# Comparisons over eight tiles, lower pieces in pairs, list and token turn one step earlier, and gates shared with ScalarE, in a mixture of experts

**Trace summary.** How to read it: one execution, slowest core, us unless ns; L and a number is a source line. 1 busy time by engine, 2 the same in 40 slices (tenths; PEclk the granted TensorE clock), 3 DMA queues, 4 the chain that set the end, 5 groups by cost and what they waited for, 6 DMA issues and landing times. The chain is left out here.

```text
span 1738.1 us, 43360 instructions
## 1 busy us (share of the span) xinstructions
PE 1680.3 (97%) x16939; PEld 949.5 (55%) x16939; DVE 1528.3 (88%) x2190; ACT 1287.9 (74%) x2435; POOL 224.9 (13%) x300
## 2 busy tenths in 40 slices
PE   8999999999999999999999999999999997599998
PEld 5645555555555555555555555555555586477777
DVE  5579999999999999999999999999999386678785
ACT  2327888888888888888888888888888824265554
POOL 0422012100010000001000000100000012134344
PEclk9999999999999999999999999999999996699999
DMA  8660443222222233223222233332220332234432
GB/s 267 205 181 20 96 102 46 39 41 42 52 52 41 45 52 50 39 41 65 42 39 39 41 54 52 59 48 40 42 39 12 110 116 72 75 109 105 130 69 37
DMA packets 95721, 122.00 MB, mean 70 GB/s; under 512 B 26124, under 2 KB 72780, under 8 KB 92412
## 3 DMA queue, kind: packets, MB, share of 16 engines
q1 hardware_dynamic: 86556, 109.23, 28.2%
q0 software_dynamic: 6144, 8.39, 2.9%
q10 hardware_dynamic: 2816, 1.61, 0.4%
HBM read 79.36 MB, written 38.54 MB: 68 GB/s over the span
## 5 line engine op out<-in xcount | busy, mean ns | idle before, releaser
L230 DVE TENSOR_REDUCE pmax<-ps 128x2 f32<-128x1024 f32 x1024 | 1192.0, 1216 | 53.5 <-PE ps L223 47.7
L1078 ACT ACTIVATE pt<-ps 128x512 f32<-128x512 f32 x2048 | 1079.0, 600 | 177.6 <-PE ps L584 157.4
L223 PE MATMUL ps<-kp,qp 48*128 48x512 f32 x2048 | 623.7, 460 | 3.0 <-DVE pmax L230 3.0
L1137 PE MATMUL ps<-pt,v_st 128*32 128x256 f32 (+1 forms) x10752 | 589.7, 335 | 0.8 <-ACT pt L1078 0.7
L584 PE MATMUL ps<-qp,kp 50*128 50x512 f32 x2048 | 560.6, 422 | 0.5 <-ACT pt L1078 0.5
L584 PEld LDWEIGHTS ps<-qp,kp 50*128 50x128 f32 x2048 | 293.0, 185 | 264.2 <-ACT pt L1078 262.3
L1137 PEld LDWEIGHTS ps<-pt,v_st 128*32 128x32 f32 x10752 | 266.3, 109 | 260.4 <-issue 187.8
L223 PEld LDWEIGHTS ps<-kp,qp 48*128 48x128 f32 x2048 | 245.9, 184 | 107.9 <-issue 89.0
L213 POOL CAST m_parts<-rowmax_t 128x32 fp32r<-128x32 f32 x64 | 13.4, 209 | 862.8 <-DVE rowmax_t L247 862.8
L446 ACT ACTIVATE pt<-ps,xb 128x512 fp32r<-128x512 f32 x32 | 21.8, 687 | 63.5 <-PE ps L613 55.8
L1520 POOL DMA_INDIRECT y<-contrib,scatter_at x32 | 55.9, 1747 | 98.4 <-DVE contrib L1652 82.7
(11 more groups left out here) (229 smaller groups left out, 1155.2 us busy)
## 6 DMA issues: line engine op xcount, KB each, us to landing
kp<-k_parts SPq DMA_DIRECT2D x186, 128.0 KB, 4.5
v_all<-L_ffn_w SPq DMA_DIRECT2D x16, 1024.0 KB, 5.5
qp<-q_parts SPq DMA_DIRECT2D x186, 64.0 KB, 4.0
k_parts<-pt SPq DMA_DIRECT2D x16, 512.0 KB, 3.3
q_parts<-pt SPq DMA_DIRECT2D x16, 512.0 KB, 2.9
o_rows<-o_sb SPq DMA_DIRECT2D x64, 128.0 KB, 3.4
sums_c<-o_rows SPq DMA_DIRECT2D x512, 0.5 KB
m_rows<-m_parts SPq DMA_DIRECT2D x256, 2.0 KB
```

The source lines that it names most:

```text
L223: last = nc.tensor.matmul(slot[:, half * CH:(half + 1) * CH], qp[rows, r, a * P:(a + 1) * P], kp[rows, r, c * CH:(c + 1) * CH], start=True ...
L230: v.reduce_max(pmax[:, u % 2, 2 * k:2 * k + 2], slot.rearrange("p (f t) -> p f t", f=2), AX.X).then_inc(groups_out, 1)
L1078: nc.scalar.activation(pt[:, s % PTS, half * CH:(half + 1) * CH], bank(n % SCORE_BANKS), ACT.Exp, scale=SCALE).then_inc(scores_out, 1)
L1137: last = mm(acc[32 * j:32 * (j + 1), first * QB:(first + many) * QB], v_st[:, h % NBUF, kt, :], probs[:, :, j * QB:(j + 1) * QB], start=kt ...
```

**Starting point.**

| | us |
|---|---|
| median of 3 runs | 1740.69 |
| lowest, highest | 1739.72, 1744.22 |
| profiled execution | 1739.92 |
| its span | 1738.1 |
| TensorE matmul busy in the span | 1680.3 |
| VectorE busy | 1528.3 |
| ScalarE busy | 1287.9 |
| GpSimd busy | 224.9 |
| expert stretch 1622.66 to 1650.33: length | 27.67 |
| in it: TensorE, VectorE, ScalarE, GpSimd busy | 26.37, 22.33, 15.89, 11.95 |

**Task.**

```python
G, idx = jax.lax.top_k(scores.T, K)          # 8 experts, K = 512 tokens each
toks = xf[idx]
h1 = relu(einsum('ekh,ehf->ekf', toks, w1) + b1[:, None, :])   # 256 -> 1024
eo = einsum('ekf,efh->ekh', h1, w2) + b2[:, None, :]           # 1024 -> 256
contrib = (eo * G[..., None]).reshape(-1, h)
y = zeros_like(xf).at[idx.reshape(-1)].add(contrib)
x = x + gb * y
```

**Change tried.**

- `make_one_hot` compares a group of eight tiles in one `tensor_tensor` with both inputs broadcast, in place of eight `tensor_scalar`; `lane` becomes bfloat16.
- The hidden buffers are laid out in two pairs, and the lower pieces 0 to 5 are made two tiles at a time; tiles 6 and 7 stay single.
- The fourth group of comparisons stands ahead of the first lower pieces; `take_list` on VectorE stands after tile 3 in place of tile 5, on ScalarE after tile 4 in place of 5, and `make_list` on TensorE after tile 5 in place of 6.
- The token turn stands after tile 4 of the second half in place of tile 5.
- The first half of the gates (`gb_tok` from the first batch's row) is written by ScalarE (`begin_gates`), the second half stays on VectorE.

```diff
@@ -1204,7 +1204,7 @@
             sel = sb2("sel", [P, E, NT], BF16)
             place_i = stage_b[:, 1, 0:E * NT].bitcast(I32).rearrange("p (e t) -> p e t", e=E)
             lane_i = stage_b[:, 1, 2 * E * NT:3 * E * NT].bitcast(I32).rearrange("p (e t) -> p e t", e=E)
-            lane = sb2("lane", [P, E, NT])
+            lane = sb2("lane", [P, E, NT], BF16)
             quarter = sb2("quarter", [P, E, NT], I32)
             score_e = stage_b[:, 1, E * NT:2 * E * NT].rearrange("p (e t) -> p e t", e=E)
             value = sb2("value", [P, E, NT, 5], BF16)
@@ -1472,11 +1472,11 @@
             tok_h = qp[:, 0:2, :].rearrange("p s (k t) -> p s k t", k=KD)
             tok_l = kp[:, 2, :].rearrange("p (s k t) -> p s k t", s=2, k=KD)
             spare = wog[:].rearrange("p b k d -> p (b k d)")
-            hid_f = [stage_b[:, 1, 0:CAP], stage_b[:, 1, CAP:2 * CAP], spare[:, 0:CAP], spare[:, CAP:2 * CAP]]
+            hid_f = [pair.rearrange("p (f t) -> p f t", f=2) for pair in (stage_b[:, 1, 0:2 * CAP], spare[:, 0:2 * CAP])]
             y_t = v_st[:].rearrange("p n k c -> p (n k c)")[:, 0:KD * CAP].rearrange("p (d t) -> p d t", d=KD)
             rows_in = [sem(f"rows_in{p}") for p in range(2)]
             gather_set, scatter_set, added = sem("gather_set"), sem("scatter_set"), sem("added")
-            gather_issued = sem("gather_issued")
+            gather_issued, second_made, gates_begun = sem("gather_issued"), sem("second_made"), sem("gates_begun")
             tok_turned, tok_out, hid_full, hid_out = sem("tok_turned"), sem("tok_out"), sem("hid_full"), sem("hid_out")
             tok_high, w2_high, w2_low = sem("tok_high"), sem("w2_high"), sem("w2_low")
             hid_high, hid_low = sem("hid_high"), sem("hid_low")
@@ -1550,6 +1550,14 @@
                         half = slice(d * P, (d + 1) * P)
                         nc.scalar.copy(w2_h[:, :, half], w2_sb[e % 2][:, :, half]).then_inc(w2_high, 1)
 
+                    def begin_gates(e):
+                        act.wait_ge(second_made, e + 1)
+                        if e > 0:
+                            act.wait_ge(contrib_ready, e * CC)
+                        for cc in range(CC):
+                            nc.scalar.activation(gb_tok[:, cc, :], mod_row[:, 0, 3, :], ACT.Copy,
+                                                 scale=second[:, 0, e, cc:cc + 1]).then_inc(gates_begun, 1)
+
                     def take_y(e, d):
                         act.wait_ge(yt_full, e * KD + d + 1)
                         if e > 0:
@@ -1562,11 +1570,12 @@
                         bias = b1_col[:, e * NF + f:e * NF + f + 1]
                         if e * NF + f >= HID_BUFS:
                             act.wait_ge(hid_low, e * NF + f + 1 - HID_BUFS)
-                        nc.scalar.activation(hid_f[f % HID_BUFS], bank(2 + f % 2), ACT.Relu, bias=bias).then_inc(hid_out, 1)
+                        nc.scalar.activation(hid_f[f // 2 % 2][:, f % 2, :], bank(2 + f % 2), ACT.Relu,
+                                             bias=bias).then_inc(hid_out, 1)
 
                     def take_hidden_high(e, f):
                         act.wait_ge(hid_out, e * NF + f + 3)
-                        nc.scalar.copy(hid_h[:, f, :], hid_f[f % HID_BUFS]).then_inc(hid_high, 1)
+                        nc.scalar.copy(hid_h[:, f, :], hid_f[f // 2 % 2][:, f % 2, :]).then_inc(hid_high, 1)
 
                     take_w2_high(0, 0)
                     take_list(0)
@@ -1579,12 +1588,14 @@
                             take_hidden(e, f)
                             if f > 0:
                                 take_hidden_high(e, f - 1)
-                            if f == 5 and e < last_e:
+                            if f == 4 and e < last_e:
                                 take_list(e + 1)
                         take_hidden_high(e, NF - 1)
                         if e == last_e:
+                            begin_gates(e)
                             break
                         take_w2_high(e, 1)
+                        begin_gates(e)
                         take_w1_high(act, e + 1)
                         take_y(e, 0)
                         take_w2_high(e + 1, 0)
@@ -1612,10 +1623,8 @@
 
                     def make_one_hot(n, g8):
                         dve.wait_ge(listed, n * 4 + (g8 + 1))
-                        for t in range(8):
-                            last = v.tensor_scalar(one_hot[:, g8 % 2, t, :], col_row[:], lane[:, n, g8 * 8 + t:g8 * 8 + t + 1],
-                                                   None, ALU.is_equal)
-                        last.then_inc(hot, 1)
+                        v.tensor_tensor(one_hot[:, g8 % 2], lane[:, n, g8 * 8:(g8 + 1) * 8].unsqueeze(2).broadcast_to([P, 8, P]),
+                                        col_row[:].unsqueeze(1).broadcast_to([P, 8, P]), ALU.is_equal).then_inc(hot, 1)
 
                     def take_list(n):
                         if n > 1:
@@ -1625,7 +1634,7 @@
                         v.tensor_copy(gather_at[:, n % 2, :], made[:, 0]).then_inc(gather_set, 1)
                         v.tensor_copy(gate[:, n, :], made[:, 1])
                         v.tensor_scalar(second[:, 0, n, :], made[:, 0], float(T), None, ALU.is_lt)
-                        v.tensor_scalar(second[:, 1, n, :], made[:, 0], float(T), None, ALU.is_ge)
+                        v.tensor_scalar(second[:, 1, n, :], made[:, 0], float(T), None, ALU.is_ge).then_inc(second_made, 1)
                         link(v.tensor_copy(token[:, n, :], made[:, 0]))
 
                     def set_scatter(e):
@@ -1634,12 +1643,8 @@
                         v.tensor_copy(scatter_at[:, e % 2, :], token[:, e, :]).then_inc(scatter_set, 1)
 
                     def spread_gates(e):
-                        if e > 0:
-                            dve.wait_ge(contrib_ready, e * CC)
                         for cc in range(CC):
-                            last = v.tensor_scalar(gb_tok[:, cc, :], mod_row[:, 0, 3, :], second[:, 0, e, cc:cc + 1], None, ALU.mult)
-                        link(last)
-                        for cc in range(CC):
+                            dve.wait_ge(gates_begun, e * CC + cc + 1)
                             last = v.scalar_tensor_tensor(gb_tok[:, cc, :], mod_row[:, 1, 3, :], second[:, 1, e, cc:cc + 1],
                                                           gb_tok[:, cc, :], ALU.mult, ALU.add)
                         link(last)
@@ -1658,10 +1663,10 @@
                         v.tensor_tensor(w2_l[:, :, half], w2_sb[e % 2][:, :, half], w2_h[:, :, half].bitcast(F32),
                                         ALU.subtract).then_inc(w2_low, 1)
 
-                    def take_hidden_low(e, f):
-                        dve.wait_ge(hid_high, e * NF + f + 1)
-                        v.tensor_tensor(hid_l[:, f, :], hid_f[f % HID_BUFS], hid_h[:, f, :].bitcast(F32),
-                                        ALU.subtract).then_inc(hid_low, 1)
+                    def take_hidden_low(e, f, many):
+                        dve.wait_ge(hid_high, e * NF + f + many)
+                        v.tensor_tensor(hid_l[:, f:f + many, :], hid_f[f // 2 % 2][:, f % 2:f % 2 + many, :],
+                                        hid_h[:, f:f + many, :].bitcast(F32), ALU.subtract).then_inc(hid_low, many)
 
                     place_values(0)
                     for g8 in range(4):
@@ -1679,14 +1684,13 @@
                         if e > 0:
                             contribute(e - 1)
                         make_one_hot(e + 1, 2)
-                        take_hidden_low(e, 0)
-                        take_hidden_low(e, 1)
                         make_one_hot(e + 1, 3)
-                        for f in range(2, 6):
-                            take_hidden_low(e, f)
+                        take_hidden_low(e, 0, 2)
+                        take_hidden_low(e, 2, 2)
                         take_list(e + 1)
-                        for f in range(6, NF):
-                            take_hidden_low(e, f)
+                        take_hidden_low(e, 4, 2)
+                        take_hidden_low(e, 6, 1)
+                        take_hidden_low(e, 7, 1)
                         take_w2_low(e, 1)
                         spread_gates(e)
                         take_w1_low(dve, e + 1)
@@ -1695,8 +1699,10 @@
                     set_scatter(last_e)
                     contribute(last_e - 1)
                     take_w2_low(last_e, 1)
-                    for f in range(NF):
-                        take_hidden_low(last_e, f)
+                    for f in (0, 2, 4):
+                        take_hidden_low(last_e, f, 2)
+                    for f in (6, 7):
+                        take_hidden_low(last_e, f, 1)
                     spread_gates(last_e)
                     dve.wait_ge(added, last_e * (16 * CC))
                     for cc in range(CC):
@@ -1770,7 +1776,7 @@
                                 pe.wait_ge(hid_low, e * NF + f + 1)
```

(4 more changed lines are left out.)

**After the run.** New time over old: 0.9968, so close to no change.

| | before | changed |
|---|---|---|
| median, us | 1743.19 (16 runs) | 1737.82 (16 runs) |
| lowest to highest, us | 1739.72 to 1746.52 | 1734.87 to 1740.23 |
| ratio to before, 95% interval | | 0.9968 (0.9960 to 0.9976) |
| span of the profiled execution, us | 1738.1 | 1736.2 |
| first token turn to the last, us | 193.73 | 189.06 |

The change is worth 0.32%, some 5.4 us, a little less than half of the forecast. The profiled spans differ by only 1.9 us because in these two executions the expert stage began at 1493.24 and at 1495.69; the stage itself became 4.35 us shorter (244.86 to 240.51 us).

What follows compares the result with a forecast made beforehand. It took the gather chain, about 26.2 us, just over TensorE's 26.0 us, as the bound; seven intervals falling from 27.65 to 26.15 us, plus first-list and end terms, gave 11.5 us less, 1729.5 us, between 1724 and 1736 us.

Steps and rivals of the forecast that it cites:

- the sum: Whole kernel: seven intervals save 10.5 us, first-list comparisons 0.7, gates 1.06, less 0.7 given back; 11.5 us less.
- the gather chain's length: Middle experts, token turn through scatters and gathers to next turn: about 26.2 us, with 9.8 us kept from first gather.
- TensorE's own period: TensorE between two token turns, without its waits for tokens and the fourth comparison group: about 26.0 us.
- The comparisons: VectorE in each expert: four eight-tile comparisons take 4.9 us, where 32 small ones take 5.6 us.
- the feared way to a slower kernel: Two broadcast operands run at half rate, 2.3 us per eight tiles; end near 1755 us; slower overall given 0.05.
- the first list: Its four comparisons were to save 0.7 us.
- the fourth group's wait: TensorE's wait of about 0.85 us before the fourth list group should go, with that group moved ahead.
- the indices: Gather indices come about 3 us earlier, but only some 1.6 us is gained because gathers stand behind the scatters.
- The gates: Half leaves VectorE for idle ScalarE, some 1.3 us each expert; at the end 1.06 us leaves the chain.
- the turn's earlier place: Turn one hidden tile earlier hides token copies under more products; 0.7 us of it comes back at the end.
- late landings: Gathers set closer behind the scatters land later and eat half of the gain, near 1735 us.

**Why the prediction was wrong.**

The forecast was 1729.5 us, 11.5 us less than before; measured were 1737.82 us, 5.4 us less than the 1743.19 us of the kernel before. The direction and the kind of limit were right, and the gain was a little less than half of what was forecast. Of the 8.3 us between the two times 2.5 us are the starting point: the forecast counted from 1740.69 us, the median of 3 runs, and over 16 runs the kernel before has 1743.19 us. (The terms of the sum make 1729.1 us and not 1729.5 us.)

**The main cause.** In the middle experts the end of a period is set by a chain: token turn, scatters on GpSimd, gathers behind them, landing, next turn. The change starts the first gather 17.0 us after the turn in place of 18.0 us, and its gain hangs on that: with the list alone put back by a step (18.3 us) the kernel took 1744.0 us, the same as before (ratio 1.0002). But the chain still ends last in four of the middle experts, so most of what the change saved on TensorE turned into waiting for the tokens, 9.0 us over four turns. Those four periods shortened by only 0.3 us each on average; 1.6 us came in the first interval, whose gather has no scatters ahead of it, and in the last, whose gather has no weight load beside it. When the tokens' landing was freed of the weight load beside it, nothing else altered, those waits vanished, every period from the second on was 25.6 us and the kernel took 1727.7 us. When the gathers were put ahead of the fourth scatter instead, it took 1727.8 us.

**The step that failed: the gather chain's length.** The prediction saw this chain and put it at 26.2 us, just over the 26.0 us that it gave TensorE: gather at 16.4 us after the turn, and 9.8 us from there to the next turn, as before. Four turns of the changed kernel waited, and their periods were 26.6, 27.2, 28.2 and 28.5 us, 27.6 us on average. The miss of 1.4 us has two terms.

- Start: 17.0 us after the turn, 0.6 us late. The second scatter took 3.27 us; it had been taken as 2.38 us, as before. (The scatters began 0.3 us sooner after the turn, which took back a part.) The eight-tile comparison has two inputs in SBUF, and this scatter, begun beside it, ended 1.45 us after the end of that comparison and the lower pieces right behind it; in the kernel before it ended 1.45 us after the lower pieces alone. With only the small comparisons put back it took 1.58 us, but the fourth took 2.31 us, and the gather began at 16.6 us.
- From first gather to turn: 9.8, 10.2, 11.2 and 11.5 us, 0.9 us above the 9.8 us that was kept for all. Of this 0.3 us are the gathers, 5.06 us from the start of the first to the start of the last where 4.75 us stood; with the small comparisons put back they were 4.13 us. The other 0.6 us are the landing, 5.6 us on average where 5.0 us stood. It lies beside a 1 MB weight load that is issued 1.1 us before the last gather; with the load held back it was 3.0 and 3.5 us in the two experts where it was 5.1 and 6.1 us. But the load stood at the same distance in the kernel before, so it explains why landings are long, and not why they grew; that stays open. One expert of the kernel before had already taken 10.8 us, and the prediction kept the 9.8 us of another.

With the small comparisons alone put back the kernel took 1733.9 us (ratio 0.9937 where the full change has 0.9968), and in a middle period the gather began 0.4 us earlier and the four gathers took 0.9 us less, while the landing took 0.1 us more. The change's first item thus saves VectorE 0.9 us in an expert and costs the kernel time. The pairs of lower pieces and the earlier token turn were not tested alone.

In addition the longest of these waits, 3.04 us, was followed by a stretch with TensorE's clock at half (1.2 GHz), and that period took 27.43 us, 1.8 us more than an undisturbed one; no term of the sum had that. TensorE's own period was 25.63 us and not 26.0 us, and the first and the last interval took no more. Against the 26.15 us forecast for each, the four waiting periods cost 5.9 us more, the one with the low clock 1.3 us more, and the first and the last 1.2 us less: 189.1 us in place of 183.1 us.

**The comparisons.** The size was right: 1.22 us for eight tiles, four in 4.7 us where 5.6 us stood. The two broadcast inputs did not slow it, so the feared way to a slower kernel did not come. In the first list, where the four stand alone, they saved 0.7 us as forecast, but only 0.4 us reached the first turn, which then followed TensorE's own products. That the fourth group's wait would go was right in the main (TensorE's waits for comparisons fell from 12.2 to 4.6 us), and that the indices would be ready some 3 us earlier as well (14.9 us after the turn). But neither is worth its time as long as the tokens come last.

**The gates.** The forecast took 1.06 us off the end for them. The gates did leave the chain of waits, but TensorE's fourth result of the last expert comes later than the gates in either order; with the gates alone back on VectorE the kernel took 1735.8 us, the same. From the last turn to the end the time grew by 0.7 us, where 0.4 us less was forecast: the 0.7 us of the turn's earlier place came back, and the gates gave next to nothing. In the middle experts VectorE was no limit after the list, and ScalarE had the time to spare, so the move neither gained nor cost.

**What the forecast came near to** is the change with its gather chain out of the way. With the weight load held in both kernels the change took the ratio from 0.9968 to 0.9905, 0.63% or 9 to 11 us, where 11.5 us was forecast. That the sizes meet is in part luck: the gates gave nothing where 1.06 us was counted, and TensorE's own period was 25.63 us where 26.0 us stood.

**The range.** It ended at 1736 us, because late landings were allowed to eat at most half of the gain; the landings, the longer scatter and gathers, the clock and the gates together took a little more than half, and the time came out 1.8 us above the range. Without the 2.5 us of the starting point it would have lain just inside, by a gain that is still less than half of the forecast.

**What to carry to other kernels.**

When two limits lie within a fraction of a microsecond of each other (26.2 and 26.0 us here), the sum rests on the one whose parts vary: take every way from gather to turn that the trace has (9.4 to 10.8 us here), not a typical one, and ask which transfer is issued beside it. Before an operation of VectorE is made larger or given a second SBUF input, look at what GpSimd issues at that time, since a queue of indirect DMAs can lose more than VectorE wins. Work taken off an engine gives time only if that engine's wait is the last to end; here one added wait ahead of a weight load was worth 0.6% on top of the change, which itself gave 0.3%.

**What the runs showed of the hardware.**

- An indirect scatter on GpSimd took 1.55 us alone, and 2.3 to 3.3 us in three places where it began while VectorE ran operations with two SBUF inputs (3.27 us, 2.38 us, and 2.31 us with the small comparisons); its end lay 1.44 to 1.45 us behind theirs. In a fourth place, in the kernel before, it began inside the first of two such subtractions, which stood 0.06 us apart, and took 1.62 us: it ended 1.43 us behind the first and did not wait for the second. Beside comparisons with one SBUF tile as input it took 1.58 us. A gather took 0.95 us alone; two that began inside one such subtraction of 128x1024 elements ended 0.82 us behind it in the changed kernel (1.67 us long) and 0.84 us behind it with the small comparisons (1.17 us long). The Trainium skill ("SBUF — State Buffer", Who interferes with whom) says that a VectorE instruction with two SBUF inputs contends with a GpSimd instruction that reads SBUF; the traces agree, with those ends, if reading its indices is what the scatter waits to do, which no run here shows by itself.
- The last gather of an expert landed 4.7 to 6.3 us after its issue with a 1 MB load issued 1.1 us before it on another queue, in 5.7 us with the load 0.3 us behind it, and in 2.7 to 3.5 us with the load held back. With the load 1.65 us behind it all gathers landed within 4.0 us. Why two experts of the changed kernel with the load at the same distance differ by 1.6 us stays open; one of the slow ones was the slowest with the load held back too (3.5 us), and took 6.0 us in the kernel before.
- TensorE's clock fell to 0.50 after its matmuls had stood idle for 2.62 us (its weight loads for 3.04 us), and in the run with the list put back after 2.38 us (0.50 at 1625.50 to 1627.50). It stayed at 1.00 after 2.33 us in the changed kernel (1620.60 to 1623.00) and after 2.41 us with the gates put back (1620.30 to 1622.70). So the length of the wait alone did not decide it.
